# Row scores of the attention in head groups, run beside attention and output projection

**Profile.** How to read it: one execution, slowest core, us unless ns; L and a number is a source line. 1 busy time by engine, 2 the same in 40 slices (tenths; PEclk the granted TensorE clock), 3 DMA queues, 4 the chain that set the end, 5 groups by cost and what they waited for, 6 DMA issues and landing times.

```text
span 915.6 us, 15064 instructions
## 1 busy us (share of the span) xinstructions
PE 724.2 (79%) x5010; PEld 398.0 (43%) x5011; DVE 559.8 (61%) x1100; ACT 290.2 (32%) x450; POOL 210.7 (23%) x259
## 2 busy tenths in 40 slices
PE   3567895788866888869843756589999999999895
PEld 2344332443333523413342433356666666665562
DVE  6997747979989797758476855622222222222386
ACT  3202454025530265126222534413333233232220
POOL 0201454014540244414200385000000000000364
PEclk9879998889979998979975897789999999999997
DMA  7199005010370013502514399612222212222598
GB/s 258 41 322 357 6 10 165 23 47 13 99 223 1 2 53 100 182 1 94 179 52 137 123 390 371 233 42 78 92 74 86 91 69 92 82 78 93 185 339 292
DMA packets 64193, 118.54 MB, mean 129 GB/s; under 512 B 7824, under 2 KB 18960, under 8 KB 64144
## 3 DMA queue, kind: packets, MB, share of 16 engines
q1 hardware_dynamic: 51520, 79.47, 26.1%
q0 software_dynamic: 7040, 25.69, 7.9%
q10 hardware_dynamic: 5584, 12.72, 4.1%
HBM read 66.34 MB, written 43.52 MB: 120 GB/s over the span
## 4 chain that ended last, share of the span: by engine, by line
PE 54%; DVE 28%; DMA 7%; ACT 5%; issue 4%; POOL 1%; SPq 1%; ACTq 0%; DVEq 0%; POOLq 0%
PE ps L1440 20%; PE ps L1453 10%; DVE W L922 9%; PE ps L1323 7%; DMA stage<-in_w 4%; PE ps L1358 4%; PE ps L1335 3%; PE ps L1422 2%; ACT W L694 2%; PE ps L1468 2%; DVE W L901 1%; DVE arena L890 1%; PE ps L1231 1%; DVE W L849 1%; PE ps L1249 1%
## 5 line engine op out<-in xcount | busy, mean ns | idle before, releaser
L1440 PE MATMUL ps<-W,arena 128*128 (+1 forms) x1320 | 214.5, 321 | 30.7 <-DVE arena L1153 30.7
L1440 PEld LDWEIGHTS ps<-W,arena 128*128 128x128 f16 x1320 | 131.2, 100 | 112.6 <-DVE arena L1153 30.2
L1173 DVE SCALAR_TENSOR_TENSOR arena<-ps,arena 128x352 f32<-128x352 f32 x55 | 28.9, 525 | 205.6 <-ACT arena L798 205.6
L1453 PE MATMUL ps<-W,arena 128*128 (+3 forms) x495 | 118.3, 384 | 7.7 <-DVE arena L1195 6.3
L1293 PE MATMUL ps<-arena,W 96*128 96x128 f16 (+3 forms) x256 | 67.0, 327 | 50.6 <-DVE arena L953 19.1
L694 ACT ACTIVATE W<-ps 128x1024 f32<-128x1024 f32 (+3 forms) x128 | 81.8, 705 | 60.7 <-PE ps L1335 60.6
L922 DVE TENSOR_REDUCE W<-ps 128x2 f32<-128x256 f32 (+3 forms) x128 | 96.2, 817 | 1.7 <-PE ps L1295 1.6
L1323 PE MATMUL ps<-W 128*32 128x128 f32 (+3 forms) x1024 | 83.9, 445 | 2.3 <-POOL W L575 2.2
L640 POOL DMA_INDIRECT W<-yd,arena x16 | 15.3, 955 | 303.9 <-DMA yd<-arena 285.1
L798 ACT ACTIVATE arena<-ps 128x352 f32<-128x352 f32 x55 | 25.5, 464 | 186.5 <-PE ps L1440 175.1
L575 POOL TENSOR_SCALAR_AFFINE_SELECT W<-W 128x256 f32<-128x256 f32 x128 | 59.0, 468 | 102.2 <-ACT W L694 100.5
(11 more groups left out here) (150 smaller groups left out, 993.2 us busy)
## 6 DMA issues: line engine op xcount, KB each, us to landing
disp<-arena SPq DMA_DIRECT2D x39, 256.0 KB, 5.6
arena<-disp SPq DMA_DIRECT2D x39, 256.0 KB, 2.6
yd<-arena SPq DMA_DIRECT2D x39, 256.0 KB, 2.0
stage<-in_w ACTq DMA_DIRECT2D x10, 704.0 KB, 8.1
W<-W SPq DMA_DIRECT2D x48, 128.0 KB, 2.6
stage<-in_w POOLq DMA_DIRECT2D x4, 1408.0 KB, 6.8
W<-in_x SPq DMA_DIRECT2D x4, 1024.0 KB, 5.4
arena<-in_x SPq DMA_DIRECT2D x4, 1024.0 KB, 6.0
```

The costliest lines, as they stand in the source:

```text
L1440: ins = pe.matmul(ps[:, 1 + 2 * k + g, 0:FF], left[:, k, c, :], w_cols(off, part * W1N + c * 2 * FF + g * FF, FF), start=(n == 0), stop=(n ...
L1453: ins = pe.matmul(ps[:, 6, :], left[0:r, k, c, :], w_cols(off, 2 * W1N + part * W2N + c * D, D, r), start=(n == 0), stop=(n == 8))
```

**Starting point.**

| | before |
|---|---|
| median of 3 runs | 913.5 us (910.47 to 916.54) |
| profiled execution, its own time | 917.29 us |
| span of the profile | 915.6 us |
| TensorE busy | 724.2 us, 79% |
| VectorE busy | 559.8 us, 61% |
| ScalarE busy | 290.2 us, 32% |
| GpSimd busy | 210.7 us, 23% |
| mean granted TensorE clock | 0.908 |

**Computes.**

```python
h = layernorm(x)
Q, K, V = h @ wq + bq, h @ wk + bk, h @ wv + bv   # 16 query heads, 4 key/value heads of 32
Q, K = rope(Q, K)                                 # rotary embedding, 512 positions
attn = softmax(where(causal, -inf, Q @ K.T) / sqrt(32))
x = x + (attn @ V) @ o_w + o_b
si, sj = ctx @ W[:, :128], ctx @ W[:, 128:]
x = x + 0.6 * sigmoid(si[:, None] + sj[None, :] + b) + 0.4 * layernorm(x)
h = layernorm(x)
# 8 experts, the best two per token by softmax(h @ gate), and one shared expert
x = x + sum(cw_e * (silu(h @ w1g_e) * (h @ w1u_e)) @ w2_e) + shared(h)
```

**Modification.** The row scores of a batch become 48 steps in four head groups (44 tiles of scores and 4 small transposes of the negated maxima). Steps 0 to 19 stand between the parts of the output projection of the batch before, steps 20 to 47 between the parts of attention. Row tiles of several heads share one bank, and the steps alternate between two banks. The negated maximum is split on VectorE, in columns, and goes to the stacked queries group by group. Sums and values of a head group have one bank each, which ScalarE (values) and VectorE (sums) empty; ScalarE copies the values, GpSimd scales them and forms their low part. ScalarE applies the normalisation of x and of the last rows; one Newton chain serves two normalisations. Of the rotary embedding VectorE keeps the exchange, the sum, the cast and the low part, without the interleaving of two chunks. The projection of the next batch stands behind attention. ScalarE issues the zeros of the dispatch buffer, ahead of the first rotary steps.

```diff
-GROUP_BANK = [4, 6, 4, 6]
-OUT_BANK = [5, 7, 5, 7]
-ROW_BANK = [0, 2, 6]
-XT_BANK = [6, 7, 0, 1]
+O_BANK, S_BANK = 4, 5
+XT_BANK = [6, 7, 6, 7]
+UNITS = [(0, 0, 4), (1, 0, 2), (1, 2, 2)] + [(t, h, 1) for t in (2, 3) for h in range(REP)]
+NU = len(UNITS)
 NQKV = D + 2 * P
+
+
+def row_work():
+
+    order = []
+    for g in range(KVH):
+        for k in range(NU):
+            order.append((g, k))
+            if g and k == 1:
+                order.append((g - 1, NU))
+    return order + [(KVH - 1, NU)]
+
+
+ROWS = row_work()
+LEAD = 20
+BESIDE_OUT = [range(0, 5), range(5, 11), range(11, 14), range(14, LEAD)]
+BESIDE = {(c, j, s): () for c in range(KVH) for j in range(NT) for s in range(2)}
+for _c in range(2):
+    _at = LEAD + 12 * _c
+    for _place, _first, _n in (((0, 0), 0, 2), ((0, 1), 2, 1), ((1, 0), 3, 2), ((1, 1), 5, 2), ((2, 0), 7, 1),
+                               ((2, 1), 8, 1), ((3, 0), 9, 1), ((3, 1), 10, 2)):
+        BESIDE[(_c,) + _place] = range(_at + _first, _at + _first + _n)
+BESIDE[(2, 0, 0)] = range(LEAD + 24, LEAD + 26)
+BESIDE[(2, 0, 1)] = range(LEAD + 26, LEAD + 27)
+BESIDE[(2, 1, 1)] = range(LEAD + 27, LEAD + 28)
...
+            sp.wait_ge(th_ok, NT * B)
             sp.wait_ge(sj_ps, B)
...
+            def scale_values(b, c):
+                pool.wait_ge(oc_ok, KVH * b + (c + 1))
+                pool.wait_ge(ri_ok, KVH * b + (c + 1))
+                pool.tensor_tensor(osb, osb, rinv, ALU.mult).then_inc(om_ok, 1)
+
+            def low_values(b, c):
+                pool.wait_ge(ohi_ok, KVH * b + (c + 1))
+                pool.tensor_tensor(oT_lo[:, c, :], osb, oT_hi[:, c, :], ALU.subtract).then_inc(oTp_ok, 1)
+
...
             def batch(b):
+                select(b, 0, 0, 8)
+                for c in range(1, KVH):
+                    select(b, c, 0, 4)
+                    scale_values(b, c - 1)
+                    select(b, c, 4, 8)
+                    low_values(b, c - 1)
+                scale_values(b, KVH - 1)
+                low_values(b, KVH - 1)
                 if has(b, 1):
-                    rope_cos(b + 1)
-                select(b)
+                    rope(b + 1)
...
+            def divide_x(b, t):
+                a.wait_ge(xln_ok, b + 1)
+                a.activation(xb[:, t, :], xb[:, t, :], ACT.Identity, bias=nmx[:, t:t + 1], scale=nw[:, 3, t:t + 1])\
+                    .then_inc(xn_ok, 1)
+
...
+            def tanh_sums(b):
                 a.wait_ge(sib_ok, b + 1)
-                a.wait_ge(x3_ok, NT * b)
+                a.wait_ge(sjc_ok, b + 1)
+                a.wait_ge(st_out, 16 * 2 * NT * b)
                 if static(b) and b == 0:
-                    a.wait_ge(wo_ok, 1)
+                    a.wait_ge(zeroed, 16 * RT)
                 for t in range(NT):
-                    a.activation(th[:, t, :], ps[:, 4, :], ACT.Tanh, bias=sib[:, t:t + 1], scale=0.5).then_inc(th_ok, 1)
-
-            def negmax(b):
-                a.wait_ge(mt_ps, b + 1)
-                a.wait_ge(nm_in, 32 * b)
-                a.activation(nm_hi[0:HEADS, :], ps[0:HEADS, 5, :], ACT.Copy, scale=-1.0).then_inc(nmhi_ok, 1)
-
-            def exps(b):
-                for u in range(PAIRS):
+                    a.activation(x3s[:, t, :], ctxT, ACT.Tanh, bias=sib[:, t:t + 1], scale=0.5).then_inc(th_ok, 1)
+
+            def form_h3(b):
+                a.wait_ge(x3ln_ok, b + 1)
+                a.wait_ge(st_out, b * (16 * 2 * NT) + 16 * NT)
+                for t in range(NT):
+                    a.activation(x3s[:, t, :], x3s[:, t, :], ACT.Identity, bias=nm3[:, t:t + 1],
+                                 scale=nw[:, 3, NT + t:NT + t + 1]).then_inc(h3_ok, 1)
+
...
+            def copy_values(b, c):
+
+                a.wait_ge(pv_ok, QUADS * b + (NT * c + NT))
+                a.wait_ge(oTp_ok, KVH * b + c)
+                a.activation(osb, ps[:, O_BANK, :], ACT.Copy).then_inc(oc_ok, 1)
+
+            def high_values(b, c):
+                a.wait_ge(om_ok, KVH * b + (c + 1))
+                a.activation(oT_hi[:, c, :], osb, ACT.Copy).then_inc(ohi_ok, 1)
 
...
+            for t in range(NT):
+                divide_x(0, t)
+            for t in range(NT):
+                high_rows(0, t)
+            a.wait_ge(zero_ok, 1)
+            with a.Fori(0, RT) as i:
+                a.dma_start(disp[bass.ds(i * P, P), :], zero).then_inc(zeroed, 16)
+            rope(0)
             a.wait_ge(wo_in, 16)
             a.activation(wo_hi, wo_stage, ACT.Copy, scale=WSCALE).then_inc(wo_hi_ok, 1)
...
             def batch(b):
-                negmax(b)
+                exps(b, 0, 0, 6)
+                negmax(b, 1)
+                exps(b, 0, 6, 8)
+                if has(b, -1):
+                    tanh_sums(b - 1)
+                exps(b, 1, 0, 2)
+                copy_values(b, 0)
+                exps(b, 1, 2, 6)
+                negmax(b, 2)
+                exps(b, 1, 6, 8)
+                high_values(b, 0)
+                exps(b, 2, 0, 2)
+                copy_values(b, 1)
+                exps(b, 2, 2, 6)
+                negmax(b, 3)
+                exps(b, 2, 6, 8)
+                high_values(b, 1)
+                exps(b, 3, 0, 2)
+                copy_values(b, 2)
                 if has(b, 1):
-                    project(b + 1)
-                exps(b)
-                context(b)
+                    divide_x(b + 1, 0)
+                    divide_x(b + 1, 1)
+                exps(b, 3, 2, 4)
                 if has(b, 1):
-                    copy_values(b + 1)
+                    divide_x(b + 1, 2)
+                    divide_x(b + 1, 3)
+                exps(b, 3, 4, 6)
+                if has(b, 1):
+                    high_rows(b + 1, 0)
+                    high_rows(b + 1, 1)
+                exps(b, 3, 6, 8)
+                high_values(b, 2)
+                copy_values(b, 3)
+                if has(b, 1):
+                    high_rows(b + 1, 2)
+                    high_rows(b + 1, 3)
+                high_values(b, 3)
+                if has(b, 1):
+                    rope(b + 1)
+                copy_context(b)
+                copy_sj(b)
+                if has(b, 1):
                     for half in range(2):
                         high_part(b, half)
                         scale_stage(b, half)
+                    negmax(b + 1, 0)
+                if has(b, -1):
+                    form_h3(b - 1)
 
             batches(a, batch)
+            tanh_sums(B - 1)
 
 
...
+            def rotate(b, k):
+
+                ch = Chain(v, ch_rope, b * N_ROPE + 2 * k)
+                wait_apart(v, qb_ok, 5 * b + k + 1, v_waits)
+                ch.link(v.stream_shuffle(sh, qb[:, k % 2, :], [(i + DK // 2) % DK for i in range(DK)]))
+                ch.link(v.tensor_tensor(sh, sh, sin_sb, ALU.mult))
+                v.wait_ge(t1_ok, 5 * b + k + 1)
+                v.tensor_tensor(t1[:, k % 2, :], t1[:, k % 2, :], sh, ALU.add).then_inc(rot_ok, 1)
+                if k == 0:
+                    v.wait_ge(kst_in, 16 * 3 * KVH * b)
+                    for part in range(2):
+                        v.wait_ge(qst_in[part], 16 * 3 * REP * b)
+                v.wait_ge(rot_ok, 5 * b + k + 1)
+                v.tensor_copy(qk_hi[:, CHUNK[k], :], t1[:, k % 2, :]).then_inc(rhi_ok, 1)
+                v.wait_ge(rhi_ok, 5 * b + k + 1)
+                v.tensor_tensor(qk_lo[:, CHUNK[k], :], t1[:, k % 2, :], qk_hi[:, CHUNK[k], :], ALU.subtract)\
+                    .then_inc(rope_ok, 1)
 
...
+            def row_maxima(b, i):
+
+                g, k = ROWS[i]
+                if k == NU:
+                    return
+                t, h, n = UNITS[k]
+                w = P * (t + 1)
+                v.wait_ge(row_ok, KVH * NU * b + (NU * g + k + 1))
+                v.tensor_reduce(m[:, g, t, h:h + n],
+                                ps[:, 7 - i % 2, 0:n * w].rearrange("p (h w) -> p h w", h=n),
+                                AX.X, ALU.max).then_inc(m_ok, 1)
+                if k == NU - 1:
+                    hi, lo = mcol[:, g, :, 0:REP], mcol[:, g, :, REP:2 * REP]
+                    v.wait_ge(m_ok, KVH * NU * b + NU * (g + 1))
+                    v.tensor_scalar(hi, m[:, g, :, :], -1.0, None, ALU.mult).then_inc(nmcol, 1)
+                    v.wait_ge(nmcol, KVH * b + (g + 1))
+                    v.scalar_tensor_tensor(out=lo, in0=m[:, g, :, :], scalar=-1.0, in1=hi, op0=ALU.mult,
+                                           op1=ALU.subtract).then_inc(nmc_ok, 1)
+
+            def invert_sums(b, c):
 
                 v.wait_ge(pv_ok, QUADS * b + (NT * c + NT))
-                v.wait_ge(oTp_ok, KVH * b + c)
-                v.transpose(sumT, ps[:, GROUP_BANK[c] + 1, :]).then_inc(rc_ok, 1)
-                v.wait_ge(rc_ok, b * (4 * KVH) + (4 * c + 1))
+                v.transpose(sumT, ps[:, S_BANK, :]).then_inc(sT_ok, 1)
+                v.wait_ge(sT_ok, KVH * b + (c + 1))
```

(186 more changed lines are left out.)

405 lines of the change are left out of this document (184 added, 221 removed).

**Estimate beforehand.** VectorE was taken to bound the attention part. Start 72, leading row steps 16, three batches of 91, last attention 43, context and output 17 give 421 against near 463; less 3, 39 us saved: 873 us, range 850 to 897.

**Effect.** New time over old: 1.056, so slower.

The kernel became slower: 964.1 us (960.9 to 968.2) against 913.5 us, a ratio of 1.056 with a 95% interval of 1.050 to 1.061.

A forecast was written before the change was run, and what follows sets the result against it.

The forecast's parts named there:

- The start: Before batch 0's row steps: zeros issued by ScalarE delay the first rotary steps 20 to 30 us; row steps start near 72.
- The period: Time of each of the three batches that follow another: 91 us, 20 less than before.
- the overlap: Row steps run beside other work: 20 beside the output projection, 28 beside attention, taking row maxima out of their own stage.
- The sum for a batch: One batch: attention and row steps 43 us, gap 3, projection, rotation and context 25, output and row steps 20; 91 expected.
- Projection, rotation and context with the gap before them: Between attention and output: 25 us, plus a gap of 3 us for the last low parts.
- Output with row steps: Output projection with 20 of the 48 row steps beside it: 20 us per batch.
- Attention with 28 row steps: Attention stretch of a batch with 28 of the 48 row steps beside it: 43 us.
- The counter-case: Zeroing costs its full 33 us, two-bank row steps stall attention, a batch takes 108 us: 930 us; slower given 0.05.
- the main sum: Up to the last output: 421 us against near 463 before; 3 us go to later tanh and gate load, leaving 39.
- The forecast of less VectorE work: VectorE per batch: scaling, division and normalised rows moved off, two Newton chains merged; 15 us less, 82 of work.

**Why the prediction was wrong.**

**The start was right.** The zeros, moved from the SP queue to ScalarE ahead of the first rotary steps, were to bring the first row score to 72 us; it came at 72.9. With the zeros issued later and all else as changed, it came at 48.8 and the kernel took 946.3 us instead of 964.1.

**The period failed.** A batch was forecast at 91 us; before it took 110.6, after 114.6. The last output product was to end at 421 us and ended at 497.3; of these 76 us, 66 lie in the three batches that follow another (338.6 us, not 273). The step that failed is the overlap: that 20 row steps would run beside the output products within 20 us, and 28 beside attention within 43 us, with VectorE's total work as the limit. The sum for a batch had four terms, and two of them failed. Projection, rotation and context with the gap before them were set at 28 us; from the end of attention to the first output product it took 23.6 us, so TensorE was done early, but the rotation was not.

**Output with row steps, set at 20 us, took 42.4.** This one term is nearly the whole miss, in two parts. First, row step 0 waited 14.3 us for the values that VectorE forms after its rotary chunks; the sum put the rotation into the 28 us of the projection, but it ended at 289.5 us, 22.4 us after the last projection product of queries and keys. Two of its steps took 5.88 and 3.94 us, where others of their kind take 0.69 and 0.43, because GpSimd's subtractions of 5.51 and 3.10 us ran beside them: with the subtraction cut to 8 columns, and no longer beside them, the two steps took 0.69 and 0.43 us and the kernel 938.8 us. In the kernel before the same subtraction held two Newton steps (small VectorE operations of a normalisation), and cutting it there gave 14.6 us, not 25.3. The Trainium skill, "SBUF — State Buffer", section "Who interferes with whom", says that a VectorE instruction with two SBUF inputs and a GpSimd instruction that reads SBUF exclude one another for the whole instruction; the trace agrees for the sum of two tensors (5.88 us beside 5.51).

Second, the leading row steps and the output products hardly overlapped. The programs of both engines alternate, and the trace has them in that order: an output product, its addition, a few row steps, the next product. VectorE waited 8.4 us for the last three products, and TensorE 5.2 us for row maxima. In the chain of waits the product (2.6 to 4.9 us) and the row maxima follow one another from 293 to 312 us. The 4.9 us are the first product behind the wait: from 290.1 to 296.4 us TensorE's granted clock was 0.50, from 296.4 to 301.5 us 0.54, and after that 1.00. With the four products put first and the row steps behind them, thus with no interleaving at all, the stretch fell from 42.4 to 36.0 us. The kernel took 954.6 us, 9.5 less, and not more: the row steps then ran at a granted clock of 0.50 throughout, and the next attention took 54.7 us at 0.88 where it had taken 48.3 at 1.00. With zeros late and products first together it took 933.6 us.

**Attention with 28 row steps, set at 43 us, took 48.6, and 54.4 in batch 0.** The profile before already showed TensorE nearly full there. The window of just that stretch in the kernel before (start and end, length, then busy time of TensorE, its weight loads, VectorE, ScalarE and GpSimd, granted clock, share and rate of the transfers):

```profile
210.30:244.90 34.60, 31.20 (x324) 10.81 (x322) 32.52 (x83) 20.37 (x32) 16.19 (x34) 1.00 0.19 64
```

In the changed kernel the same stretch has TensorE busy for 41.0 of 48.6 us, 9.8 us more, and idle for 4.2 us more, at a granted clock of 1.00 in both, the upper of its two levels (2.4 GHz). In batch 0 the same stretch took 54.4 us at 0.88, behind 17.3 us of row steps alone at 0.50; before the change it took 34.4 us there at 1.00. The new waits in batch 1's attention (in all, times, longest) are for ScalarE's copy of the negated maxima, for the bank of the sums, and for the maxima on their way to the stacked queries:

```profile
PE ps L1473 <- ACT arena L763: 2.8, 2, 1.4
PE ps L1495 <- DVE arena L1050: 1.3, 1, 1.3
PE ps L1509 <- DMA W<-arena: 1.1, 1, 1.1
```

The 28 steps hold 16.2 us of row maxima on VectorE, and attention became 14.0 us longer; TensorE's transposes of the next x, moved there as well, hold 2.2 of its 9.8 us more. So most of what was to be hidden was paid, and in batch 0, where the clock was lower, attention became 20.0 us longer.

**The main cause.** The kernel became slower because the spread row steps were not hidden, and so nothing paid for the 20.5 us by which the zeros delayed the start. The change takes a stage of 24.4 us of row scores out of a batch, and 5.3 us out of the projection, and pays more than that elsewhere: 14.1 us longer attention, and 42.4 us of output, wait and row steps where output and wait alone took 22.8. That leaves a batch no shorter (114.6 against 110.6 us). By the runs, moving the zeros gave back 17.8 us and putting the output products first as well another 12.7 (933.6 us with both). With GpSimd's subtraction cut as well it took 917.8 us, against 900.8 for the kernel before with the same cut: 15.9 us from it here, 14.6 there, so once the zeros and the order of the products are put right, the hold of VectorE beside GpSimd's subtraction costs both kernels nearly the same, while on the changed kernel as it stands the cut gave 25.3 us. The 17 us that are left are, by the two traces, the row steps in and ahead of attention and the clock behind them; no run isolated them.

**The counter-case was nearer.** The prediction named a way to 930 us: the zeros at full price, and row steps that hand two banks to and fro until a batch takes 108 us. In kind both happened: the zeros delayed the start by 20.5 us, not by 33, and a batch took 114.6 us. The counter-case did not have the wait of 14.3 us before row step 0, nor the clock, and put the stall into attention alone. Its own terms, 33 us of zeros and three batches of 108, add up to near 939 us and not 930; the 39 us of the main sum likewise give 874.5 us off 913.5, not 873. Neither slip changes the outcome.

**The forecast of less VectorE work was right in direction, half in size, and did not matter.** It was to fall by 15 us a batch, from 97 to 82; in the four stretches of batch 1 it is 89.1 us, and over the span it fell by 19.2 us. VectorE's work was added up per batch as a bound, although in the stretch that decided, from 257 to 316 us, the end was set by the order of dependent steps: first VectorE's own chain, two steps of it held, and then steps that alternate between two engines.

**What to carry to other kernels.**

Work that is put beside another stage is hidden only if the engine that waits there has other work next in its own order; list, for each engine, what stands behind the instruction that waits, and whether it needs that wait. Where one of the two engines is already nine tenths busy (31.2 of 34.6 us here), expect what the moved work costs on that engine to be added to the stage; here TensorE had 9.8 us more and the stage became 14.0 us longer. Issuing transfers took the time of the engine that issues them (29.6 us of ScalarE for 39 here), so look at what stands behind them in its queue before moving them.

**What the runs showed of the hardware.**

A VectorE cast, with one input, was also held beside GpSimd's subtraction: 3.94 us, against 0.43 with the subtraction cut to 8 columns and out of its way. So were two operations on 128x4 elements, 4.97 and 3.81 us against 0.16 and 0.17. In these cases neither the size of the VectorE instruction nor a second input decided whether it was held, and each of the four ended within 0.6 us of the end of GpSimd's subtraction.

The leading row steps, which pass two banks between TensorE and VectorE, had TensorE busy for 13.0 of 17.3 us in batch 0 at a granted clock of 0.50, the lower of its two levels (1.2 GHz), behind a wait of 8.6 us. The attention behind them began at it: 0.72 over its first 16.8 us, 0.95 over the rest (columns as in the window above).

```profile
72.90:90.20 17.30, 13.03 (x62) 5.18 (x63) 13.84 (x22) 0.59 (x1) 1.79 (x2) 0.50 0.53 172
90.20:107.00 16.80, 15.12 (x101) 6.46 (x102) 8.56 (x17) 5.66 (x9) 3.21 (x8) 0.72 0.01 1
107.00:144.60 37.60, 32.09 (x318) 14.24 (x316) 20.19 (x50) 22.97 (x38) 16.81 (x30) 0.95 0.09 30
```

The row scores of the kernel before ran without a pause for their first 5 us (162.0 to 167.4) and at 0.90 over their stage with TensorE busy for 17.7 of 24.4 us. So in the changed kernel this stage, in which TensorE only supplies VectorE, cost time in the next one as well.
